# A DLRM tower on one core: the one-table step third in every pair, table splits as two list steps, and a reordered tail

## The chip, the cores and the metric

The kernel runs on one core of a Trainium2 chip. Five engines work side by side, each with an instruction stream of its own: TensorE (PE, with PEld for its weight loads), VectorE (DVE), ScalarE (ACT), GpSimd (POOL) and SyncE (SP), which here only issues DMAs. They wait for one another through semaphores that the kernel sets by hand. The metric is the time of one execution in microseconds.

## The reference

For each of 2048 samples one row is read from each of 26 tables; with a given dense row that makes 27 vectors of 128. All 351 pairwise dot products, behind the dense row, go through two hidden layers and an output column.

```python
e = jnp.stack([tbl_0[ids[:, 0]], ..., tbl_25[ids[:, 25]]], axis=1)
all_vecs = jnp.concatenate([dense_proj[:, None, :], e], axis=1)
interactions = jnp.einsum('bnd,bmd->bnm', all_vecs, all_vecs)
z = jnp.concatenate([dense_proj, interactions[:, rows, cols]], axis=1)   # rows < cols
h = jnp.concatenate([z, dense_proj], axis=1)
h = jnp.maximum(h @ W_top1 + b_top1, 0.0)      # 607 x 512
h = jnp.maximum(h @ W_top2 + b_top2, 0.0)      # 512 x 256
y = h @ W_top3
```

## The kernel before

The batch is cut into 16 tiles of 128 samples, two of them a pair (pairs 0 to 7; a "unit" is the MLP work of one pair). For every pair the 26 table rows come in two ways.

**Ten small tables are selected.** They lie whole in SBUF, each as a high and a low part (hi, lo) whose sum is the table. Four steps serve a pair: three of three tables (8 selects each) and the one-table step (10 selects). A select multiplies a one-hot matrix, built by VectorE from the ids (L690), with hi and with lo (L446): 6 matmuls in a three-table select, 2 in a one-table select. VectorE has three buffers for one-hots, so it builds the one three selects ahead, and only after TensorE has used up the buffer. `bank_s` is four PSUM banks, two to a step; ScalarE evicts a step into `vecs` (evict), and a step waits for the eviction of the step two before it. `SELECTIONS` is the order of the steps. Table k is split by ScalarE (hi, L561) and then by VectorE (lo = raw - hi, L676); the raw buffers are three, so SyncE loads table k + 3 only after lo of table k.

**Sixteen tables are gathered** by GpSimd, one indirect DMA for a tile and a table (L419), in four groups of four a tile. A group is transposed by TensorE into the single bank `bank_t` (L461) and stored by ScalarE; the next group waits for that store.

**Products** of a tile are 8 pieces of 32 small matmuls (L477), into `bank_g`; after four pieces a "copy" by ScalarE (L561) and VectorE (L701) takes them to `products`. When both halves of a tile are copied, SyncE packs them by 12 small DMAs (L330) into `packed`, from where ScalarE and VectorE split them again (packed_hi, packed_lo, L709) for the first layer: hidden1 in 4 parts of 9 matmuls and a dense part (L496, L485), each followed by a relu on ScalarE (L634); hidden2 in 2 halves (L538), each followed by the output on VectorE (L732, L734). `bank_m` is a single bank: a part of hidden1 waits for the relu of the part before. A few last uses have other banks (`AFTER_GROUPS`, `LAST_USES`). The pack of the last two tiles goes by SyncE and GpSimd together into a part of `vecs`.

**The order is one list**, `PLAN`. Every engine runs through it and executes its own share of each step, in order. `weave` puts other steps behind the n-th select of a stretch; most of them come as a `clump(t, g)`: group g of tile t, two product pieces of tile t - 1, at times a copy, and parts of hidden1 and hidden2 of earlier units. The first half of pair i carries the clumps of tile 2i - 1, the second half those of tile 2i. In pairs 2 and 7 (`THIRD`) the one-table step is third of four, elsewhere it is last. Behind the last select the tail of the list is written out by hand.

## Time and profile before

| | |
|---|---|
| runs | 383.57, 381.69, 384.06 us (median 383.57) |
| profiled execution | 381.76 us |
| its span, first to last instruction | 380.0 us |
| busy: PE / DVE / ACT / POOL | 91% / 56% / 50% / 71% |
| mean granted clock of TensorE | 0.991 |
| matmuls | 6144, of them 4096 products |
| chain that ended last | PE 79%, DMA 6%, DVE 6%, ACT 3% |

The span is what the trace covers; 1.8 us of the profiled execution lie outside it. Times in the trace count from the span's start. In its views a bracket behind a row gives the idle time before it and who ended it; "issue" is idle time for which the trace shows no cause. Matmuls overlap in the array: each row lasts longer than the distance to the next.

### The profile page before, as it was taken

Reading aid. Unit: us, or ns where it says so; the run is one execution under the profiler, and the core shown is the slowest. Engines: PE = TensorE matmul, PEld = TensorE weight load, DVE = VectorE, ACT = ScalarE, POOL = GpSimd, SP = SyncE. Lnnn points to the kernel's source line nnn. Section 1 sums busy time; section 2 is a strip of 40 time slices with the busy share of each in tenths; the row PEclk is TensorE's granted clock in tenths of the full one; section 3 lists DMA queues with packets and bytes.
Section 4 is the critical chain, followed back from the end, with each engine's and each line's share of the span. In section 5 each row is a group of like instructions: output and inputs, shape, how many; then the busy total and the mean of one; then the engine's idle time right before and its main releaser. Section 6 shows DMA issues by size and latency. Waiting matters only on the chain.

```text
span 380.0 us, 13890 instructions
## 1 busy us (share of the span) xinstructions
PE 345.6 (91%) x6144; PEld 311.6 (82%) x6144; DVE 213.0 (56%) x422; ACT 191.8 (50%) x324; POOL 270.6 (71%) x276
## 2 busy tenths in 40 slices
PE   0588889989889999999999999999999999997986
PEld 0588878878778989888997899888998899885766
DVE  2589789735464565465644576465644576434132
ACT  2254645647454566263555465362566464564521
POOL 5787777777777778777777777777877777773130
PEclk9999999998999999999999999999999999999899
DMA  7989745442443332334333432343433433321010
GB/s 218 249 203 273 215 109 143 142 86 68 116 103 97 77 106 72 99 103 109 79 71 98 115 110 72 83 120 85 100 70 98 114 81 93 74 69 39 15 22 1
DMA packets 23927, 39.88 MB, mean 105 GB/s; under 512 B 6602, under 2 KB 14906, under 8 KB 23868
## 3 DMA queue, kind: packets, MB, share of 16 engines
q0 software_dynamic: 8576, 16.89, 17.7%
q1 hardware_dynamic: 11260, 13.20, 14.0%
q10 hardware_dynamic: 4032, 8.91, 8.1%
q8 instruction: 48, 0.79, 0.8%
q14 instruction: 11, 0.09, 0.1%
HBM read 35.87 MB, written 0.01 MB: 94 GB/s over the span
## 4 chain that ended last, share of the span: by engine, by line
PE 79%; DMA 6%; DVE 6%; ACT 3%; SPq 3%; issue 2%; ACTq 0%; DVEq 0%
PE bank_s L446 40%; PE bank_g L477 13%; PE bank_m L496 8%; PE bank_t L461 7%; PE bank_m L538 5%; DMA products<-in_tbl 4%; PE bank_m L485 3%; SPq L330 2%; DVE lo L676 2%; DVE onehot L690 2%; ACT vecs L561 1%; ACT hi L561 1%; DMA vecs<-products 1%; PE bank_s L538 1%; PE bank_s L496 1%
## 5 line engine op out<-in xcount | busy, mean ns | idle before, releaser
L419 POOL DMA_INDIRECT gathered<-in_tbl,ids_all x256 | 262.8, 1027 | 79.8 <-issue 77.7
L446 PE MATMUL bank_s<-onehot,hi 125*128 125x256 f32 x656 | 176.5, 306 | 19.3 <-DVE lo L676 13.4
L446 PE MATMUL bank_s<-onehot,lo 125*128 125x256 f32 x656 | 164.8, 286 | 0.1
L690 DVE TENSOR_SCALAR onehot<-spread,row 125x768 fp32r<-125x768 int32 (+1 forms) x246 | 128.3, 556 | 63.8 <-PE bank_s L446 55.8
L446 PEld LDWEIGHTS bank_s<-onehot,hi 125*128 125x128 f32 x656 | 126.8, 193 | 27.4 <-issue 12.0
L446 PEld LDWEIGHTS bank_s<-onehot,lo 125*128 125x128 f32 x656 | 127.6, 195 | 0.4
L561 ACT ACTIVATE vecs<-bank_t 128x512 f32<-128x512 f32 x64 | 77.9, 1218 | 56.3 <-PE bank_t L461 47.6
L701 DVE COPY products<-bank_g 26x416 f32<-26x416 f32 x64 | 37.7, 589 | 57.2 <-PE bank_g L477 47.0
L477 PEld LDWEIGHTS bank_g<-vecs 128*26 128x26 f32 x4096 | 47.0, 104 | 23.5 <-issue 22.1
L477 PE MATMUL bank_g<-vecs 128*26 128x26 f32 x4096 | 58.6, 192 | 7.1 <-issue 5.0
L561 ACT ACTIVATE vecs<-bank_s 128x256 f32<-128x256 f32 (+1 forms) x112 | 48.4, 610 | 12.6 <-PE bank_s L446 12.2
L561 ACT ACTIVATE products<-bank_g 26x416 f32<-26x416 f32 x64 | 33.0, 515 | 19.1 <-PE bank_g L477 15.5
L634 ACT ACTIVATE hidden<-bank_m,small 128x256 f32<-128x256 f32 x28 | 13.3, 473 | 57.4 <-PE bank_m L485 57.4
L461 PE MATMUL bank_t<-ident,gathered 128*128 128x128 f32 x256 | 39.4, 277 | 0.0
L461 PEld LDWEIGHTS bank_t<-ident,gathered 128*128 128x128 f32 x256 | 31.2, 143 | 2.9 <-issue 0.2
L496 PE MATMUL bank_m<-packed_hi,w_hi 128*128 128x256 f32 (+2 forms) x84 | 25.4, 303 | 3.8 <-DVE packed_lo L709 3.6
L538 PE MATMUL bank_m<-w_sb,hidden 128*128 128x256 f32 x104 | 25.8, 391 | 0.6 <-ACT hidden L634 0.6
L496 PE MATMUL bank_m<-packed_hi,w_lo 128*128 128x256 f32 (+2 forms) x84 | 24.2, 288 | 0.0
L496 PE MATMUL bank_m<-packed_lo,w_hi 128*128 128x256 f32 (+2 forms) x84 | 24.1, 286 | 0.0
L538 PEld LDWEIGHTS bank_m<-w_sb,hidden 128*128 128x128 f32 x104 | 18.7, 190 | 3.6 <-ACT hidden L634 1.0
L496 PEld LDWEIGHTS bank_m<-packed_hi,w_hi 128*128 128x128 f32 (+2 forms) x84 | 16.4, 196 | 5.3 <-issue 3.5
L732 DVE TENSOR_TENSOR bank_m<-bank_m,hidden 128x256 f32<-128x256 f32 x13 | 5.6, 433 | 23.6 <-PE bank_m L538 23.6
(51 smaller groups left out, 178.3 us busy)
## 6 DMA issues: line engine op xcount, KB each, us to landing
spread<-in_ids_select ACTq DMA_DIRECT2D x20, 384.0 KB
gathered<-in_tbl,ids_all POOLq DMA_INDIRECT x256
products<-in_tbl SPq DMA_DIRECT2D x9, 448.0 KB
dense<-in_dense_t SPq DMA_DIRECT2D x8, 128.0 KB, 3.8
spread<-in_ids_select ACTq DMA_DIRECT2D x7, 128.0 KB
packed<-products SPq DMA_DIRECT2D x14, 64.0 KB
spread<-in_ids_select SPq DMA_DIRECT2D x2, 384.0 KB
products<-in_w_pairs SPq DMA_DIRECT2D x1, 768.0 KB, 4.7
```

Source lines behind the costliest of these rows:

```text
L330: return engine.dma_start(to[row:row + (n1 - n0) * (m1 - m0), k, s * P:(s + 1) * P], products(t)[n0:n1, m0 - 1:m1 - 1, :])
L419: pool.indirect_dma_start(out=gathered[:, t % 2, SLOT_OF_GROUP[g] + j, :], out_offset=None, in_=tables[f - 1][:, :], in_offset=bass.Indire ...
L446: last = nc.tensor.matmul(dst[:, at:at + COLS], part[0:SEL_P, c * D:(c + 1) * D], onehot[0:SEL_P, number % HOT_SLOTS, j * COLS:(j + 1) * C ...
L461: last = nc.tensor.transpose(bank_t[:, j * P:(j + 1) * P], gathered[:, t % 2, SLOT_OF_GROUP[g] + j, :], ident[:, :])
L477: last = nc.tensor.matmul(bank_g[h][32 * j:32 * j + N_PER, r * N_PER:(r + 1) * N_PER], vecs[:, t % VEC_SLOTS, b, 0:N_PER], vecs[:, t % VEC ...
L485: return nc.tensor.matmul(mlp_bank(use_of(unit, c))[:, 0:COLS], w1_dense[:, c * P:(c + 1) * P], dense[:, unit % DENSE_SLOTS, :], start=fir ...
L496: last = nc.tensor.matmul(dst[:, 0:COLS], w[0:rows, k, c * P:(c + 1) * P], x[0:rows, k, :], start=start and n == 0, stop=stop and n == 2)
L538: last = nc.tensor.matmul(mlp_bank(use)[:, 0:H2], hidden[:, k, half * P:(half + 1) * P], w2_sb[:, k, :], start=k == 0, stop=k == HC1 - 1)
L561: return nc.scalar.activation(dst, src, ACT.Copy)
L634: nc.scalar.activation(dst, mlp_bank(use)[:, 0:COLS], ACT.Relu, bias=small[:, col:col + 1]).then_inc(s_m_act, 1)
L690: nc.vector.tensor_scalar(onehot[0:SEL_P, number % HOT_SLOTS, 0:n * COLS].rearrange("p (k b) -> p k b", k=n), ids_of(u, SEL_P), rows[0:SEL ...
L701: last = nc.vector.tensor_copy(products(t)[:, :, b:b + GRAM_ROWS], bank_g[h][32 * j:32 * j + N_PER, 0:GRAM_ROWS * N_PER] .rearrange("p (r ...
```

## The change

No computation is added or taken away. Four things move.

1. `SELECTIONS`: the one-table step (3) is third in every pair from 2 on.
2. The list step ("table", k), in which ScalarE made hi and VectorE lo, is two steps, `table_hi` and `table_lo`, and the lo stands two or more selects behind its hi. Pairs 0 and 1 are woven in one stretch.
3. The clumps of the first half stand behind selects 4, 8, 12, 16 (before 3, 7, 11, 15), those of the second behind 10, 13, 16, 18 (before 2, 5, 8, 18 where the one-table step came last); the copy of the second half of an even tile moves from the third clump behind it to the next clump; splits stand one select later, those of unit 0 four.
4. The tail: the products of tile 13 stand in two clumps instead of four, dense parts and groups in another order, and the last hidden1 part of unit 6 writes `bank_t` too, so that it needs no relu before it.

```diff
-THIRD = (2, PAIRS - 1)
-SELECTIONS += [(i, q) for i in range(2, PAIRS) for q in ([0, 1, 3, 2] if i in THIRD else [0, 1, 2, 3])]
+STEP_ORDER = [0, 1, 3, 2]
+SELECTIONS += [(i, q) for i in range(2, PAIRS) for q in STEP_ORDER]
...
-AFTER_GROUPS = LAST_USES - 1
+AFTER_GROUPS = (LAST_USES - 3, LAST_USES - 1)
...
-    if not second and i >= 2:
+    if t == 4:
+        before = {1: [("hidden1", 0, 0)], 2: [("hidden1", 0, 2)]}.get(g, [])
+        after = {1: [("hidden1", 0, 1)], 2: [("hidden1", 0, 3)], 3: [("hidden2", 0, 0)]}.get(g, [])
+    elif not second and i >= 2:
         before = {0: [("hidden1", i - 2, 1)], 1: [("hidden1", i - 2, 2)], 2: [("hidden1", i - 2, 3)]}.get(g, [])
...
+    if g == 0 and not second and i >= 2:
+        before = [("copy", t - 2, 1)] + before
     mine = products_of(t - 1, (2 * g, 2 * g + 1)) if t else []
-    if g == 0 and not second and i in THIRD:
-        before = [("copy", t - 2, 1)] + before
-    if t and g % 2 and not (g == 3 and second and (t + 1) // 2 in THIRD and i > 0 and t > 1):
+    if t and (g == 1 or g == 3 and (not second or t < 3)):
         mine.append(("copy", t - 1, g // 2))
...
-    out = [("lead",)] + [("table", k) for k in range(3)]
-    out += weave(chunks_of(0, 0) + chunks_of(1, 0),
-                 {5: [("table", 3)], 9: [("table", 4)], 13: [("table", 5)], 16: [("table", 6)]})
...
+    out = [("lead",)] + [(part, k) for k in range(3) for part in ("table_hi", "table_lo")]
+    early = {at: [("table_hi", k)] for at, k in ((4, 3), (8, 4), (12, 5), (16, 6), (20, 7), (24, 8), (29, 9))}
+    early.update({at: [("table_lo", k)] for at, k in ((6, 3), (10, 4), (14, 5), (18, 6), (22, 7), (27, 8), (33, 9))})
...
+        first = {4 * g + 4: clump(t - 1, g) for g in range(NGROUPS)}
+        second = {at: clump(t, g) for g, at in enumerate((10, 13, 16, 18))}
...
-            first = {at: clump(t - 1, g) for g, at in enumerate((3, 7, 11, 15))}
-            first.update({12 + k: [step] for k, step in enumerate(split_of(i - 2))})
-            second = {at: clump(t, g) for g, at in enumerate((2, 5, 8, 18))}
+            for k, step in enumerate(split_of(i - 2)):
+                first[13 + k] = [step]
         if i == last:
-            second = {10: [("copy", t - 2, 1), ("hidden1", i - 2, 1), ("group", t, 0)] + products_of(t - 1, (0, 1)),
-                      12: [("hidden1", i - 2, 2), ("group", t, 1)] + products_of(t - 1, (2, 3)) + [("copy", t - 1, 0)],
-                      14: [("hidden1", i - 2, 3), ("group", t, 2)] + products_of(t - 1, (4, 5)),
-                      16: products_of(t - 1, (6, 7)) + [("copy", t - 1, 1)],
+            second = {10: [("copy", t - 2, 1), ("group", t, 0)] + products_of(t - 1, (0, 1)) + [("hidden1", i - 2, 1)]
+                      + products_of(t - 1, (2, 3)) + [("copy", t - 1, 0)],
+                      13: [("group", t, 1)] + products_of(t - 1, (4, 5)) + [("hidden1", i - 2, 2)]
+                      + products_of(t - 1, (6, 7)) + [("copy", t - 1, 1)],
+                      16: [("hidden1", i - 2, 3), ("group", t, 2)],
                       18: [("group", t, 3), ("hidden2", i - 2, 0)]}
...
-    out += split_of(unit) + [("hidden1", unit, 0), ("group", t, 2), ("hidden1", unit, 1), ("group", t, 3)]
-    out += [("hidden1", unit, 2)]
-    for g in range(NGROUPS):
-        out += products_of(t, (2 * g, 2 * g + 1)) + {1: [("copy", t, 0)], 3: [("copy", t, 1)]}.get(g, [])
-        out += [("dense", last, g + 1)] if g < 3 else []
-    out += [("hidden1", unit, 3), ("last_split", 0), ("hidden2", unit, 0), ("hidden2", unit, 1), ("last_split", 1)]
+    out += split_of(unit) + [("group", t, 2), ("dense", last, 1), ("hidden1", unit, 0), ("group", t, 3)]
+    out += [("hidden1", unit, 1)] + products_of(t, (0, 1)) + [("dense", last, 2)] + products_of(t, (2, 3))
+    out += [("copy", t, 0), ("dense", last, 3)] + products_of(t, (4, 5)) + [("hidden1", unit, 2)]
+    out += products_of(t, (6, 7)) + [("copy", t, 1), ("hidden1", unit, 3), ("last_split", 0)]
+    out += [("hidden2", unit, 0), ("hidden2", unit, 1), ("last_split", 1)]
...
-                if c > 0:
+                if use in AFTER_GROUPS:
+                    pe.wait_ge(s_t_act, TILES * NGROUPS)
+                elif c > 0:
                     pe.wait_ge(s_m_act, unit * HC1 + c)
...
-                        pe.wait_ge(s_m_act, unit * HC1 + (HC1 if use < LAST_USES else k + 1))
+                        ready = HC1 if unit < PAIRS - 2 else max(k + 1, HC1 - 1) if unit < PAIRS - 1 else k + 1
+                        pe.wait_ge(s_m_act, unit * HC1 + ready)
```

How the rows of three places stand before and after (line numbers are each kernel's own, so the same line reads L690 and L694).

VectorE at the start, tables 3 to 6, before: lo is the table's low part, onehot a one-hot for a select of three tables, "x4" four in a row.

```order
L690 TENSOR_SCALAR onehot<-spread,row 125x768 x5
L676 TENSOR_TENSOR lo<-products,hi 125x1024
L690 TENSOR_SCALAR onehot<-spread,row 125x768 x4
L676 TENSOR_TENSOR lo<-products,hi 125x1024
L690 TENSOR_SCALAR onehot<-spread,row 125x768 x4
L676 TENSOR_TENSOR lo<-products,hi 125x1024
L690 TENSOR_SCALAR onehot<-w_sb,row 125x768 x3
L676 TENSOR_TENSOR lo<-products,hi 125x1024
```

The same place after:

```order
L694 TENSOR_SCALAR onehot<-spread,row 125x768 x6
L680 TENSOR_TENSOR lo<-products,hi 125x1024
L694 TENSOR_SCALAR onehot<-spread,row 125x768 x4
L680 TENSOR_TENSOR lo<-products,hi 125x1024
L694 TENSOR_SCALAR onehot<-spread,row 125x768 x3
L694 TENSOR_SCALAR onehot<-w_sb,row 125x768
L680 TENSOR_TENSOR lo<-products,hi 125x1024
L694 TENSOR_SCALAR onehot<-w_sb,row 125x768 x4
L680 TENSOR_TENSOR lo<-products,hi 125x1024
```

Each lo now stands one to three one-hots later in VectorE's order.

VectorE from the splits of a unit (packed_lo) to the second copy of the odd tile, in the first half and the beginning of the second half of pair 3, before (COPY is a copy of products, 125x256 a one-hot of the one-table step):

```order
L709 TENSOR_TENSOR packed_lo<-packed,packed_hi 123x256
L690 TENSOR_SCALAR onehot<-spread,row 125x768
L701 COPY products<-bank_g 26x26x16 x2
L690 TENSOR_SCALAR onehot<-spread,row 125x768 x6
L701 COPY products<-bank_g 26x26x16 x2
L690 TENSOR_SCALAR onehot<-spread,row 125x256 x10
L690 TENSOR_SCALAR onehot<-spread,row 125x768 x3
L701 COPY products<-bank_g 26x26x16 x2
```

And after:

```order
L713 TENSOR_TENSOR packed_lo<-packed,packed_hi 123x256
L694 TENSOR_SCALAR onehot<-spread,row 125x256 x8
L694 TENSOR_SCALAR onehot<-spread,row 125x768 x3
L705 COPY products<-bank_g 26x26x16 x2
L694 TENSOR_SCALAR onehot<-spread,row 125x768 x3
L705 COPY products<-bank_g 26x26x16 x2
L694 TENSOR_SCALAR onehot<-spread,row 125x768 x5
L705 COPY products<-bank_g 26x26x16 x2
```

The first COPY of each, the even tile's second half, has moved behind the one-table step's one-hots, and the three copies stand closer to one another.

ScalarE in the tail, from the splits of unit 6 on, before (hidden is a relu, vecs<-bank_t the store of a group):

```order
L561 ACTIVATE packed_hi<-packed 123x256
L634 ACTIVATE hidden<-bank_m,small 128x256
L561 ACTIVATE vecs<-bank_t 128x4x128
L634 ACTIVATE hidden<-bank_m,small 128x256
L561 ACTIVATE vecs<-bank_t 128x4x128
L634 ACTIVATE hidden<-bank_m,small 128x256
L561 ACTIVATE products<-bank_g 26x26x16 x4
L634 ACTIVATE hidden<-bank_m,small 128x256
```

And after:

```order
L565 ACTIVATE packed_hi<-packed 123x256
L565 ACTIVATE vecs<-bank_t 128x4x128
L638 ACTIVATE hidden<-bank_m,small 128x256
L565 ACTIVATE vecs<-bank_t 128x4x128
L638 ACTIVATE hidden<-bank_m,small 128x256
L565 ACTIVATE products<-bank_g 26x26x16 x2
L638 ACTIVATE hidden<-bank_m,small 128x256
L565 ACTIVATE products<-bank_g 26x26x16 x2
L638 ACTIVATE hidden<-bank_t,small 128x256
```

The last two groups each come one relu earlier, the third relu stands between the two copies of tile 15, and the fourth reads bank_t.

## Rows read from the trace of the kernel before

**Rows 1.** The page's first part, busy time of the engines.
```profile
PE 345.6 (91%) x6144; PEld 311.6 (82%) x6144; DVE 213.0 (56%) x422; ACT 191.8 (50%) x324; POOL 270.6 (71%) x276
```

**Rows 2.** Waits over the whole span: us in total, times, the longest.
```profile
POOL gathered L419 <- issue: 77.7, 255, 0.3
...
PEld bank_g L477 <- issue: 22.1, 97, 0.5
...
PE bank_s L446 <- DVE lo L676: 13.4, 3, 10.7
```

**Rows 3.** Pieces of the chain that ended last: start, us, what.
```profile
110.91 2.16 PE bank_s L446 x18
...
317.65 4.08 PE bank_s L446 x26
...
337.73 0.63 SPq L330
```

**Rows 4.** Timeline of VectorE, 15 to 54: start, us, what, idle before.
```profile
22.14 2.53 DVE L690 TENSOR_SCALAR onehot<-spread,row 125x768 fp32r<-125x768 int32 x4
25.26 1.23 DVE L676 TENSOR_TENSOR lo<-products,hi 125x1024 fp32r<-125x1024 f32 x1 [0.58 <-ACT hi L561]
...
39.30 1.23 DVE L676 TENSOR_TENSOR lo<-products,hi 125x1024 fp32r<-125x1024 f32 x1 [0.91 <-ACT hi L561]
...
49.81 1.49 DVE L676 TENSOR_TENSOR lo<-hidden,hi 125x1280 fp32r<-125x1280 f32 x1 [1.16 <-ACT hi L561]
```

**Rows 5.** Timeline of TensorE, matmuls behind early waits.
```profile
27.07 0.38 PE L446 MATMUL bank_s<-onehot,hi 125*128 125x256 f32 x1 [1.13 <-DVE onehot L690]
...
51.89 0.39 PE L446 MATMUL bank_s<-onehot,hi 125*128 125x256 f32 x1 [1.75 <-DVE onehot L690]
...
54.14 0.28 PE L446 MATMUL bank_s<-onehot,hi 125*128 125x256 f32 x1
...
105.42 0.36 PE L496 MATMUL bank_m<-packed_hi,w_hi 128*128 128x256 f32 x1 [0.93 <-DVE packed_lo L709]
```

**Rows 6.** Timeline of ScalarE, three of its table splits.
```profile
24.14 2.03 ACT L561 ACTIVATE hi<-products 125x1024 fp32r<-125x1024 f32 x2
...
38.20 1.06 ACT L561 ACTIVATE hi<-products 125x1024 fp32r<-125x1024 f32 x1 [1.54 <-DMA products<-in_tbl]
...
48.44 1.33 ACT L561 ACTIVATE hi<-hidden 125x1280 fp32r<-125x1280 f32 x1
```

**Rows 7.** Timeline of TensorE: one clump's products, and the last group.
```profile
280.27 0.73 PE L477 MATMUL bank_g<-vecs 128*26 128x26 f32 x64
...
354.78 0.60 PE L461 MATMUL bank_t<-ident,gathered 128*128 128x128 f32 x4
```

**Rows 8.** Timeline of weight loads, the second clump's products of tile 9.
```profile
242.18 0.46 PEld L477 LDWEIGHTS bank_g<-vecs 128*26 128x26 f32 x45 [0.17 <-issue]
243.10 0.18 PEld L477 LDWEIGHTS bank_g<-vecs 128*26 128x26 f32 x8 [0.47 <-issue]
243.81 0.16 PEld L477 LDWEIGHTS bank_g<-vecs 128*26 128x26 f32 x5 [0.53 <-issue]
```

**Rows 9.** Timeline of SyncE: the pack of tile 8, the packs of 12 and 13.
```profile
234.16 8.94 SPq L330 DMA_DIRECT2D packed<-products  x12
...
324.27 22.42 SPq L330 DMA_DIRECT2D packed<-products  x24
```

**Rows 10.** More pieces of the chain that ended last, in the tail.
```profile
346.05 2.00 DMA packed<-products
...
349.62 1.31 PE bank_m L496 x9
...
363.48 3.94 DMA vecs<-products
```

**Rows 11.** Busy time by stretch; behind POOL the granted clock, DMA share, GB/s.
```profile
350.50:354.50 4.00, 4.00 (x20) 3.60 (x19) 0.00 (x0) 1.67 (x2) 2.60 (x5) 0.57 0.31 47
```

**Rows 12.** GpSimd's last gather, and its queue's packets from 345.0 to 345.8.
```profile
343.11 0.94 POOL L419 DMA_INDIRECT gathered<-in_tbl,ids_all  x1 [0.30 <-issue]
...
q0 software_dynamic: 17, 0.01, 5.8%
```

More of the change, by code:

```diff
@@ L130, in clump @@
         after = {0: [("hidden2", i - 2, 1)]}.get(g, [])
-    if not second and i >= 2:
+    if t == 4:
+        before = {1: [("hidden1", 0, 0)], 2: [("hidden1", 0, 2)]}.get(g, [])
+        after = {1: [("hidden1", 0, 1)], 2: [("hidden1", 0, 3)], 3: [("hidden2", 0, 0)]}.get(g, [])
+    elif not second and i >= 2:
         before = {0: [("hidden1", i - 2, 1)], 1: [("hidden1", i - 2, 2)], 2: [("hidden1", i - 2, 3)]}.get(g, [])
-        if t == 4 and g == 0:
-            before = [("hidden1", 0, 0)]
-            after = [("hidden1", 0, 1)]
-        if g == 3:
-            after = [("hidden2", i - 2, 0)]
+        after = {3: [("hidden2", i - 2, 0)]}.get(g, [])
+    if g == 0 and not second and i >= 2:
+        before = [("copy", t - 2, 1)] + before
     mine = products_of(t - 1, (2 * g, 2 * g + 1)) if t else []
-    if g == 0 and not second and i in THIRD:
-        before = [("copy", t - 2, 1)] + before
-    if t and g % 2 and not (g == 3 and second and (t + 1) // 2 in THIRD and i > 0 and t > 1):
+    if t and (g == 1 or g == 3 and (not second or t < 3)):
         mine.append(("copy", t - 1, g // 2))
@@ L160, in plan @@
     last = PAIRS - 1
-    out = [("lead",)] + [("table", k) for k in range(3)]
-    out += weave(chunks_of(0, 0) + chunks_of(1, 0),
-                 {5: [("table", 3)], 9: [("table", 4)], 13: [("table", 5)], 16: [("table", 6)]})
-    out += weave(chunks_of(0, 1) + chunks_of(1, 1),
-                 {3: [("table", 7)], 4: clump(0, 0), 7: [("table", 8)], 8: clump(0, 1), 12: clump(0, 2), 15: clump(0, 3)})
-    out += weave(chunks_of(0, 2) + chunks_of(0, 3), {2: [("table", 9)]}) + [("w1",)]
+    out = [("lead",)] + [(part, k) for k in range(3) for part in ("table_hi", "table_lo")]
+    early = {at: [("table_hi", k)] for at, k in ((4, 3), (8, 4), (12, 5), (16, 6), (20, 7), (24, 8), (29, 9))}
+    early.update({at: [("table_lo", k)] for at, k in ((6, 3), (10, 4), (14, 5), (18, 6), (22, 7), (27, 8), (33, 9))})
+    for at, step in ((20, clump(0, 0)), (24, clump(0, 1)), (28, clump(0, 2)), (31, clump(0, 3))):
+        early[at] = early.get(at, []) + step
+    out += weave(chunks_of(0, 0) + chunks_of(1, 0) + chunks_of(0, 1) + chunks_of(1, 1) + chunks_of(0, 2) + chunks_of(0, 3),
+                 early) + [("w1",)]
     out += weave(chunks_of(1, 2) + chunks_of(1, 3), {1: clump(1, 0), 4: clump(1, 1), 7: clump(1, 2), 18: clump(1, 3)})
@@ L505, in hidden1_part @@
                         pe.wait_ge(s_w1_lo, 1)
-                if c > 0:
+                if use in AFTER_GROUPS:
+                    pe.wait_ge(s_t_act, TILES * NGROUPS)
+                elif c > 0:
                     pe.wait_ge(s_m_act, unit * HC1 + c)
@@ L528, in hidden2_part @@
                     pe.wait_ge(s_w2, 16)
-                if use == AFTER_GROUPS:
-                    pe.wait_ge(s_t_act, TILES * NGROUPS)
-                elif half > 0 and use < LAST_USES:
+                if half > 0 and unit < PAIRS - 2:
                     pe.wait_ge(s_m_dve, unit * HALVES + half)
@@ L650, in _ @@
                     load_spread(act, *step[1:])
-                elif step[0] == "table":
+                elif step[0] == "table_hi":
                     split_table(*step[1:])
@@ L740, in _ @@
                     build(CHUNKS_BEFORE[u] + c + HOT_SLOTS)
-                elif step[0] == "table":
+                elif step[0] == "table_lo":
                     split_table(*step[1:])
```

7 lines of the change are left out of this document (3 added, 4 removed).

## The prediction

> **What bounds the kernel now.** I read the page first. TensorE is busy 91% of the span, VectorE and ScalarE have room at 56% and 50%, GpSimd stands between [rows 1]. So a gain can only come out of TensorE's idle time, and the next question is who ends it. The view of waits says so by pairs of engines [rows 2]: TensorE stood 13.4 us for VectorE's table splits (10.7 of it in one piece, the start of the kernel), and its weight loads for the products stood 22.1 us in 97 pieces for nothing that the trace can name ("issue"). The row of the gathers is no wait on anybody: GpSimd's 256 gathers have 0.30 us of issue between them, 77.7 us in 255 gaps, none longer than 0.3 us. GpSimd never waits for TensorE; the gathers run at their own pace and end when they end. I keep that for the end of the argument.
>
> Then I went through TensorE's instructions in the order of the list and looked for steps that take longer than their kind. A one-hot matmul starts every 0.12 us (18 of them in 2.16 us, [rows 3]), so a three-table step costs 0.72 us. Four kinds of hole remain.
>
> **Early holes.** VectorE builds the one-hots 0.63 us apiece (four in 2.53 us) and splits tables in one queue. It stood idle before three splits, 0.58, 0.91 and 1.16 us, each time for ScalarE's half of the same table [rows 4]. Behind each split the one-hots queue, and TensorE stands for them: 1.13 us before the matmul at 27.07 and 1.75 us before that at 51.89 [rows 5]. ScalarE was late in the first case because table 4 stood behind the eviction of the first step, in the third because table 9 stood behind a group's store and an eviction; in the second (38.20) it waited 1.54 us for the table's DMA [rows 6].
>
> **The first split of packed.** At 105.42 TensorE had waited 0.93 us for packed_lo [rows 5], and it waited again for the second and the third chunk; against the 1.4 us that a hidden1 part takes elsewhere this one cost about 2.1 us more.
>
> **Holes inside the products.** 64 products take 0.73 us undisturbed [rows 7]. Those of tile 9 from 242.18 on came in pieces: 45 loads, 0.47 us of nothing, 8 loads, 0.53 us of nothing, 5 loads, and so on, 1.5 us lost [rows 8]. No semaphore stands in that code. What the places have in common is SyncE: every clump with such a loss lies in the time in which SyncE issues its 12 pack DMAs, here 234.16 to 243.10 [rows 9], or within a microsecond behind. I found 1.5 us lost in the second clump of tiles 5, 7 and 9, 8.2 us after the pack began, and 0.2 to 0.5 us in most others under a pack; clumps outside a pack lost nothing.
>
> **The tail.** The chain of waits at the end [rows 10] goes through the pack of tile 13, which lands at 348.05; TensorE stands 2.3 us for it, and for 3.4 us after that it runs at the lower of its two clocks, 1.2 instead of 2.4 GHz (granted 0.57 in the mean from 350.5 to 354.5, [rows 11]), at 0.21 instead of 0.12 us a matmul. After the last products at 362.2 nothing is left but latency: copies, a DMA of 3.94 us, splits, 24 + 16 matmuls: 17.8 us to the end.
>
> **The change part by part.** No instruction is added or removed; all is order, one PSUM bank, and waits.
>
> Early. Table 4's hi now stands ahead of the eviction, table 9's ahead of a store and an eviction, and each lo two steps behind its hi, so that VectorE builds one-hots meanwhile. I ran the new order by hand from these durations (0.63 a build, 1.23 a split, 0.72 a step, a build only when the one-hot three before it is used up). The split of table 5 still ends at 30.1, so that table 8 still lands at 38.2 and ScalarE's store of group (0, 1) behind it still ends near 40.4; TensorE then waits 0.6 us for that store instead of 1.3 for a one-hot. It begins the one-table step at 50.9 instead of 54.1 [rows 5]. Gain 3.0 us (the three idle times alone are 2.65). Bounds: 1.2, if only the last hold goes; 3.6.
>
> Pair 2. hidden1(0, 0) moves one clump later, but so do the splits before it (behind one-hot steps 11 to 13 instead of 7 to 9), and ScalarE now has a copy, a group's store and an eviction ahead of them. I get packed_lo complete at about 109.8 with TensorE arriving at 107.65: 1.4 us lost instead of 2.1. Gain 0.6, between -0.5 and 1.
>
> Pairs 3 to 6. The one-table step goes third and the copy of the even tile's second half moves from its own clump to behind that step. VectorE then finishes that copy about 6.0 us after the one-table step begins, as in pair 7 now, where the one-table step began at 318.3 (0.7 us into the piece from 317.65, [rows 3]) and the pack at 324.27 [rows 9]. The pack of the even tile thus starts 2.7 us later than today, by my count, against TensorE's work: the next tile's first clump lies just before it, the second 4 to 5 us into it instead of 8.2, the third near its end. The case nearest to that is pair 7, where those clumps, 4.0 and 8.7 us into the pack, lost 0.4 and 0.1 us. So three losses of 1.5 become 0.4 to 0.6; pair 6, which had only 0.3, loses a bit. The odd tile's pack meets clumps one step further on (4 and 8 instead of 3 and 7), no change that I can price. Gain 2.5 us. Bounds: -1, if the clumps at 4 to 5 us meet what tile 9's met, and 5, if all goes.
> Cover elsewhere in the pair: the eviction of the second step now stands on ScalarE behind a relu and a store, and ends about 6.3 us after that step; the first instruction that needs it is the fourth step's first matmul, at 8.9 us. I cost it at nothing; the margin is 2.6 us.
>
> Tail. With products 13 in two clumps the pack of tile 13 is free to start when that of tile 12 is issued: 6.0 + 9.3 us behind the start of pair 7's second half (a pack takes 8.9 us, that one a little more), instead of 19.5 (337.7 against 318.3, [rows 3]). It lands before TensorE needs it. The 2.3 us go, the 3.4 us of low clock behind them (1.3 us lost), and about 1 us in which hidden1(6, 1) and hidden2(6, 0) waited for a relu, since the last hidden1 of unit 6 now writes bank_t. Gain 4.6, between 3 and 5.5.
>
> Sum on TensorE's side: 3.0 + 0.6 + 2.5 + 4.6 = 10.7, that is 380.0 - 10.7 = 369.3 us of span.
>
> **What takes its place.** The last gather is issued at 343.11 + 0.94 = 344.05 and the gathers' queue is empty at about 345.8 [rows 12]. Its transposes, group (15, 3), start at 354.78 today [rows 7]: 8.9 us to spare. By the sum above TensorE would be there at about 343: too early by 2 to 3 us. GpSimd, which waits for nobody, does not get faster. Behind that group stand, now and then, the same steps: hidden1(6, 1) and (6, 2), all products of tile 15, the three dense parts (today 354.6 to 362.2; I get 7.9 us), then the 17.8 us of latency. 345.8 + 7.9 + 17.8 = 371.5 us. The later of 369.3 and 371.5 counts: a span of 371.5, 8.5 us less. The profiled execution took 381.76 us in all, 1.8 more than its span and 1.8 under the median of 383.57; I apply the difference to the median: 375.1, and write 375.4 for the little that never closes up.
>
> The Trainium skill ("Runtime: NRT & Kernel Launch", Instruction fetch mechanics) says that an engine's instructions come in blocks of 256 by its own DMA queue and that crossing a block costs little, mostly hidden. By that page the holes in the products are not fetch and should not be counted on either way; the sum without their term would be 371.8 instead of 369.3, and the result the same, since 371.5 and 371.8 nearly tie.
>
> **Rivals.**
> 1. *The low clock moves to the end.* TensorE will stand 2 to 3 us for the last gathers, as it stood 2.3 before the fall at 350.5. If it falls behind group (15, 3), the last chain pays what pair 6 paid and some matmuls more, 1.3 to 1.8 us: 373.1 of span, 377. For it: the one case in the tail. Against: the wait comes in two pieces, before groups (15, 2) and (15, 3). Chance 0.15.
> 2. *TensorE's side stays the bound.* The holes of the products merely move, and the early gain is 2 rather than 3: 380 - (2 + 0 - 1 + 4) = 375 of span, 378.6. Chance 0.17.
> 3. *Little comes of it.* Only the last early hold goes (1.2), pair 2 and the products each lose 1, the tail gains 3: 380 - 2.2, 381.4, within 1%. Or TensorE stands elsewhere for a third of what it saves. For it: a list this dense has hidden ties everywhere, and I followed them. Chance 0.13.
> 4. *Slower.* The eviction of the second step is later on ScalarE than I count, in each of the five pairs 3 to 7, and the fourth step's first matmul waits for it. Each microsecond beyond the margin of 2.6 costs 5 us; from 1.7 beyond (4.3 later than counted) the change gains nothing, from 2.5 it is slower by over 1%, 388. For it: ScalarE's idle time is made of waits like this. Against: it needs an error as large as all the work that I count there, a relu, a store and the eviction. Chance 0.04.
> 5. *The forecast*: gathers bound, 374 to 376.5. Chance 0.51.
>
> **How the numbers follow.** 1% is 3.8 us, about what a measurement of this kernel can tell from no change. Faster by more than that: 0.51 + 0.15 + 0.17 = 0.83. Within: 0.13. Slower: 0.04. The range holds cases 5, 1 and 2 and reaches down by 2.5 us, for gathers that end a little earlier: 372.8 to 379.8.
>
> **What would show it.** In the new profile: no idle time of VectorE for ScalarE's hi behind 20 us (right) or as now (wrong); the one-table step of pair 0 at 51 instead of 54; issue waits before the product loads of 22.1 us falling by 2 to 4, with none of 0.5 us twice in a row in pairs 3 to 5; no 2.3 us before hidden1(6, 0); and above all a wait of bank_t's transposes for DMA gathered in tile 15, with the last gather still issued near 343. If that wait is missing and the time is 376 or more, TensorE's side was misjudged; if the gathers end elsewhere than 344, the floor was. A new wait of a one-hot matmul for ScalarE's vecs in each pair would be case 4.

## The result and the profile after

The changed kernel takes 371.85 us (median of 4 runs, 367.8 to 372.45) against 382.63 us before (4 runs, 381.05 to 384.06). The ratio is 0.970, with a 95% interval of 0.961 to 0.978; here and below such a ratio is worked out from fast runs alone and is not the quotient of the two medians. On two other occasions (e0 and e9 below) the same kernel gave 371.48 against 381.09 (0.973, 0.968 to 0.978) and 370.54 against 382.38 (0.970, 0.965 to 0.975). So it is faster by 10 to 12 us. The forecast was 375.4, its range 372.8 to 379.8: right in sign, and 3.5 us too slow.

The profiled execution of after: 372.44 us, span 370.6. Its page and its waits, answering [rows 1] and [rows 2]:

```profile
PE 340.2 (92%) x6144; PEld 307.5 (83%) x6144; DVE 215.1 (58%) x422; ACT 191.9 (52%) x324; POOL 263.3 (71%) x276
```

```profile
POOL gathered L422 <- issue: 76.2, 250, 0.3
...
PEld bank_g L480 <- issue: 18.7, 84, 0.5
...
PE bank_s L449 <- DVE lo L680: 14.8, 4, 11.1
```

TensorE's idle time fell. GpSimd's busy time fell too, from 270.6 to 263.3 us, for the same 256 gathers; this bears on the forecast more than any other line. The early splits on VectorE, answering [rows 4], have lost their idle times (start, us, what):

```profile
30.39 1.25 DVE L680 TENSOR_TENSOR lo<-products,hi 125x1024 fp32r<-125x1024 f32 x1
...
48.41 1.49 DVE L680 TENSOR_TENSOR lo<-hidden,hi 125x1280 fp32r<-125x1280 f32 x1
```

The weight loads of tile 9's second clump, answering [rows 8]: one hole of 0.3 us instead of three of some 0.5.

```profile
238.38 0.48 PEld L480 LDWEIGHTS bank_g<-vecs 128*26 128x26 f32 x46 [0.17 <-issue]
239.16 0.27 PEld L480 LDWEIGHTS bank_g<-vecs 128*26 128x26 f32 x18 [0.30 <-issue]
```

The same clump of tile 5 still has them:

```profile
155.19 0.46 PEld L480 LDWEIGHTS bank_g<-vecs 128*26 128x26 f32 x45 [0.17 <-issue]
155.99 0.15 PEld L480 LDWEIGHTS bank_g<-vecs 128*26 128x26 f32 x5 [0.34 <-issue]
156.67 0.19 PEld L480 LDWEIGHTS bank_g<-vecs 128*26 128x26 f32 x8 [0.52 <-issue]
```

The tail: the last gather (GpSimd), answering [rows 12], and its transposes (TensorE), answering [rows 7].

```profile
335.94 0.94 POOL L422 DMA_INDIRECT gathered<-in_tbl,ids_all  x1 [0.30 <-issue]
```

```profile
340.90 0.66 PE L464 MATMUL bank_t<-ident,gathered 128*128 128x128 f32 x4 [0.62 <-ACT vecs L565]
...
344.20 0.60 PE L464 MATMUL bank_t<-ident,gathered 128*128 128x128 f32 x4
```

The last gather is issued 7.2 us earlier than before (335.94 instead of 343.11). It landed at 338.5 and the weight loads of its transposes began at 344.0, so it had 5.5 us to spare, not the 2 to 3 us of waiting that I had forecast. The clock stayed at the upper level, 2.4 GHz, in this execution, at 350.5 too, answering [rows 11] (us; busy of PE, PEld, DVE, ACT, POOL; granted clock; DMA share, GB/s):

```profile
350.50:354.50 4.00, 3.68 (x84) 3.15 (x84) 1.18 (x2) 1.49 (x3) 0.00 (x0) 1.00 0.02 4
```

### The profile page after: what moved, and what is told of

It reads as the page before. It is cut to its first block, busy times and chain, and to the rows that moved or that the text cites. A ratio compares the mean times of both kernels' runs of the same rounds, so it can differ in the third digit from the quotient of the medians.

```text
span 370.6 us, 13890 instructions
## 1 busy us (share of the span) xinstructions
PE 340.2 (92%) x6144; PEld 307.5 (83%) x6144; DVE 215.1 (58%) x422; ACT 191.9 (52%) x324; POOL 263.3 (71%) x276
## 4 chain that ended last, share of the span: by engine, by line
PE 80%; DVE 7%; DMA 6%; ACT 3%; issue 2%; SPq 1%; ACTq 0%; DVEq 0%
PE bank_s L449 40%; PE bank_g L480 14%; PE bank_m L499 8%; PE bank_t L464 7%; PE bank_m L542 6%; DMA products<-in_tbl 5%; PE bank_m L488 3%; DVE onehot L694 3%; DVE lo L680 2%; ACT vecs L565 1%; DMA vecs<-products 1%; PE bank_s L542 1%; PE bank_s L499 1%; DVE products L705 1%; PE bank_s L488 1%
## 5 line engine op out<-in xcount | busy, mean ns | idle before, releaser
L422 POOL DMA_INDIRECT gathered<-in_tbl,ids_all x256 | 255.5, 998 | 79.9 <-issue 76.2
L694 DVE TENSOR_SCALAR onehot<-spread,row 125x768 fp32r<-125x768 int32 (+1 forms) x246 | 129.5, 562 | 61.9 <-PE bank_s L449 53.0
L449 PEld LDWEIGHTS bank_s<-onehot,hi 125*128 125x128 f32 x656 | 126.3, 193 | 25.5 <-issue 11.5
L480 PEld LDWEIGHTS bank_g<-vecs 128*26 128x26 f32 x4096 | 45.4, 103 | 21.0 <-issue 18.7
L480 PE MATMUL bank_g<-vecs 128*26 128x26 f32 x4096 | 56.3, 191 | 4.9 <-issue 3.9
L464 PEld LDWEIGHTS bank_t<-ident,gathered 128*128 128x128 f32 x256 | 30.1, 140 | 4.3 <-ACT vecs L565 1.8
L542 PE MATMUL bank_m<-w_sb,hidden 128*128 128x256 f32 x104 | 25.7, 390 | 0.0
L499 PE MATMUL bank_m<-packed_hi,w_hi 128*128 128x256 f32 (+2 forms) x81 | 23.9, 295 | 1.6 <-DVE packed_lo L713 1.4
L499 PE MATMUL bank_m<-packed_lo,w_hi 128*128 128x256 f32 (+2 forms) x81 | 22.9, 283 | 0.0
L499 PE MATMUL bank_m<-packed_hi,w_lo 128*128 128x256 f32 (+2 forms) x81 | 22.9, 282 | 0.0
L565 ACT ACTIVATE hi<-products 125x1024 fp32r<-125x1024 f32 x9 | 9.5, 1059 | 25.8 <-DMA products<-in_tbl 25.8
```

Of the source, the lines that this page charges most:

```text
L422: pool.indirect_dma_start(out=gathered[:, t % 2, SLOT_OF_GROUP[g] + j, :], out_offset=None, in_=tables[f - 1][:, :], in_offset=bass.Indire ...
L449: last = nc.tensor.matmul(dst[:, at:at + COLS], part[0:SEL_P, c * D:(c + 1) * D], onehot[0:SEL_P, number % HOT_SLOTS, j * COLS:(j + 1) * C ...
L464: last = nc.tensor.transpose(bank_t[:, j * P:(j + 1) * P], gathered[:, t % 2, SLOT_OF_GROUP[g] + j, :], ident[:, :])
L480: last = nc.tensor.matmul(bank_g[h][32 * j:32 * j + N_PER, r * N_PER:(r + 1) * N_PER], vecs[:, t % VEC_SLOTS, b, 0:N_PER], vecs[:, t % VEC ...
L499: last = nc.tensor.matmul(dst[:, 0:COLS], w[0:rows, k, c * P:(c + 1) * P], x[0:rows, k, :], start=start and n == 0, stop=stop and n == 2)
L542: last = nc.tensor.matmul(mlp_bank(use)[:, 0:H2], hidden[:, k, half * P:(half + 1) * P], w2_sb[:, k, :], start=k == 0, stop=k == HC1 - 1)
```

## The experiments

All times are medians. The kernel before was run beside each group of kernels: 381.09 us (23 runs) beside the first four, 381.17 (17) beside the next four, 382.38 (11) and 381.8 (11) beside the last two pairs. Differences are taken to these. In brackets stands the 95% interval of a difference of medians, drawn from the two sets of runs. A moment at which a step "began" is that of its first weight load.

### One part alone

**e1_early** and its opposite **e11_oldearly**, the early part of the list alone and undone:

```diff
-    out = [("lead",)] + [("table", k) for k in range(3)]
+    out = [("lead",)] + [(part, k) for k in range(3) for part in ("table_hi", "table_lo")]
...
+    out += weave(chunks_of(0, 0) + chunks_of(1, 0) + chunks_of(0, 1) + chunks_of(1, 1) + chunks_of(0, 2) + chunks_of(0, 3), early) + [("w1",)]
```

> The kernel before with the early part of the list alone from after (splits of ScalarE and VectorE as separate steps, pairs 0 and 1 woven in one stretch). Theory A (my prediction's term): the one-table step of pair 0 begins 3.0 us earlier (51 instead of 54) and, since nothing behind it stands still for another reason, the time falls by 3.0 us, 379.6. Theory B (from comparing the two profiled executions): the table's DMA sets the start of that step, it begins only 0.7 to 1.8 us earlier and the time falls by 1 to 2 us. Rival C: the lower clock stretch at 84 to 88 us of before is set off by the early waits and goes with them; then a further 1 to 2 us, in all 3 to 4, with TensorE at full clock there. The part from pair 3 on must look as in the kernel before; if the gathers now end at 337 and not 344, their pace is chance.

> The changed kernel with the early part of the list as in the kernel before (undone: splits of ScalarE and VectorE as separate steps, the weaving of pairs 0 and 1). If the early part is worth the same here as alone (2.4 us by e1), 373.5 to 374. Gathers: in the three profiles with the old early part the 64th gather was done 85.0 to 85.8 us after the first, with the new one 82.4 to 83.6 in eight; it must be 85 or more here, if the table splits beside them set this, and the last gather then ends at 342 or later, with TensorE ready for it at 346, so that it does not bind.

e1 took 378.65, 2.4 us less than before (0.8 to 3.8). e11 took 372.95, 1.5 to 2.4 us more than after in its two repetitions. The one-table step of pair 0 began at 52.0 in the mean of ten profiles with the new early part (51.1 to 53.3) and at 54.3 in the mean of four with the old one (53.5 to 55.9). The term of 3.0 was thus too large by some 0.6: TensorE got there at 52, not 50.9. (In the profile of after itself it was 53.3, only 0.7 earlier than the 54.0 of before.) e1 had no stretch at the lower clock at 84 to 88 us, where before had one, and the mean granted clock was 0.994 in its 12 runs against 0.991 in the 23 of before. So rival C of its expectation is not excluded: part of the 2.4 us may be clock. The second expectation of e11 fell: its 64th gather was done 83.8 us after the first, as in kernels with the new early part (82.4 to 83.9), so this part alone does not set the gathers' pace.

**e2_pairs**, the middle alone (pairs 2 to 7, with THIRD made STEP_ORDER; early part and tail as before).

> The kernel before with the middle alone from after: one-table step third in pairs 3 to 6, clumps, copies and splits of pairs 2 to 7 one to four selects later; early part and tail as before. Theory A (my terms): pair 2 gives 0.6, pairs 3 to 6 give 2.5, together 3.1, 379.5. Theory B (from the two profiles): 5 to 7 us, since the holes in the products of pairs 3 to 6 nearly all vanish; issue waits ahead of the products' weight loads near 18.7 instead of 22.1 us, time about 377. Under B the second clump of an odd tile keeps its hole.

375.37: 5.7 us less than before (3.3 to 8.1), where my terms said 3.1. Issue waits ahead of the products' loads were 19.2 us, as theory B said. Its last point failed: the second clumps of tiles 5 to 11 kept no hole of 1.5 us, but lost 0.4 to 0.6 us each.

**e3_tail**, the tail alone.

```diff
-AFTER_GROUPS = LAST_USES - 1
+AFTER_GROUPS = (LAST_USES - 3, LAST_USES - 1)
...
-    out += split_of(unit) + [("hidden1", unit, 0), ("group", t, 2), ("hidden1", unit, 1), ("group", t, 3)]
+    out += split_of(unit) + [("group", t, 2), ("dense", last, 1), ("hidden1", unit, 0), ("group", t, 3)]
```

> The kernel before with the tail alone from after: products of tile 13 in two clumps, groups and dense parts in another order, the last hidden1 of unit 6 in bank_t. Theory A (my term): 4.6 us, 378.0, the wait of 2.3 us for the pack of tile 13 and the low clock behind it gone. Theory B (from the two profiles): about 2 to 3, because group (15, 0) stands behind other holes; 380. Floor theory: the last group waits for its gathers, if they end at 344 as in the profiled execution of before; with this edit alone TensorE comes to it at about 350, so no wait of group (15, 3) for DMA.

379.48 (372.57 to 381.78): 1.6 us less than before, with a wide interval (0.3 to 3.7), where my term said 4.6. The times are no firm measure of this part: ten of the 12 lie between 378.31 and 381.78, and two, 375.41 and 372.57, far below. By these two alone the gain would be 7 us. The profiles say more. In them, the second half of pair 7 to the end takes 61.7 to 62.8 us with the old tail (three profiles) and 59.0 to 60.8 with the new one (seven): 2.5 us in the mean.

**e0_after**, the changed kernel again.

> The changed kernel once more, unchanged, beside the three parts. If the three terms add up, its gain is the sum of theirs within 2 us. The gathers: if their end at 337 is a result of the change, it is there again within 1 us, and the executions of the three partial kernels that leave pairs 3 to 6 as before show 344; if it is chance, it lies anywhere between 336 and 345 in all of them.

371.48, 9.6 us less than before (7.9 to 11.6). The parts give 2.4 + 5.7 + 1.6 = 9.8, unrounded: they add up, as far as intervals this wide can tell. The gathers do not repeat within 1 us, so their end at 337 is not simply a result of the change; whether it is chance alone is taken up below. GpSimd's last gather and TensorE's last transposes in this profile:

```profile
339.25 0.94 POOL L422 DMA_INDIRECT gathered<-in_tbl,ids_all  x1 [0.30 <-issue]
```

```profile
344.92 0.60 PE L464 MATMUL bank_t<-ident,gathered 128*128 128x128 f32 x4
```

Issued at 339.25 here and at 335.94 in the first profile of the same kernel. It landed at 342.7, 2.0 us ahead of its transposes.

### Is there a floor?

**e6_late**, four small DMAs ahead of the gathers of tile 15:

```diff
+                if t == TILES - 1:
+                    for k in range(4):
+                        pool.dma_start(pause[0:4, :], small_cols[0:4, 0:4]).then_inc(s_pause, 16)
+                        pool.wait_ge(s_pause, 16 * (k + 1))
```

> The changed kernel with four small DMAs, one waited for after the other, on GpSimd ahead of the gathers of tile 15, some 8 to 10 us. Nothing is left out. Floor theory (the mechanism of my prediction, with the slack measured in the two profiled executions of after, 5.5 and 2.0 us between the landing of the last gather and its transposes): the time rises by the delay less 2 to 5.5 us, by 3 to 8 us, and the trace shows TensorE or its weight loads waiting for gathered in tile 15. Rival: the transposes are held by the store of the group before and not by the gathers, and the time stays within 1 us.

378.17, 6.7 us above e0. GpSimd stood 8.1 us, and TensorE now waits (waits over the whole span, and its last transposes):

```profile
PE bank_t L470 <- DMA gathered<-in_tbl,ids_all: 12.8, 4, 8.8
```

```profile
350.12 0.63 PE L470 MATMUL bank_t<-ident,gathered 128*128 128x128 f32 x4 [1.77 <-DMA gathered<-in_tbl,ids_all]
```

The last gather landed at 350.0 and the span ended at 375.9: 25.9 us behind, against 25.7 in my working (7.9 + 17.8). So the mechanism is real, and its length was right.

**e8_moved**, two steps moved so that TensorE comes earlier:

```diff
-        before = {1: [("hidden1", 0, 0)], 2: [("hidden1", 0, 2)]}.get(g, [])
-        after = {1: [("hidden1", 0, 1)], 2: [("hidden1", 0, 3)], 3: [("hidden2", 0, 0)]}.get(g, [])
+        before = {2: [("hidden1", 0, 1)], 3: [("hidden1", 0, 3)]}.get(g, [])
+        after = {1: [("hidden1", 0, 0)], 2: [("hidden1", 0, 2)], 3: [("hidden2", 0, 0)]}.get(g, [])
...
-    out += split_of(unit) + [("group", t, 2), ("dense", last, 1), ("hidden1", unit, 0), ("group", t, 3)]
+    out += split_of(unit) + [("dense", last, 1), ("group", t, 2), ("hidden1", unit, 0), ("group", t, 3)]
```

> The changed kernel with two steps moved: hidden1(0, 0) stands behind group (4, 1) and its products instead of ahead of them (the parts behind it one place later each), and the dense part 1 of the last unit ahead of group (15, 2) instead of behind it. Theory: in all four profiles of kernels with the new middle, hidden1(0, 0) was entered 0.6 us early and then stood 0.9 us for packed_lo; 1.9 us of other work ahead of it takes 1.0 to 1.5 us away, and the 0.7 us that TensorE stands ahead of group (15, 2) falls by 0.3. The time then falls by 1.3 to 1.8 us against after, to about 370, still above the floor that the gathers set (their last landing at 338.5 to 342.7 plus 26.3 us, 365 to 369 of span, 367 to 371 in all). Rival: hidden2(0, 0) or a relu now waits instead, or the gathers are the bound in half of the executions; within 0.7 us of after.

> The changed kernel once more beside e8, unchanged: 371.5 within 0.7 us, the last gather landing between 338.5 and 343, before its transposes.

e8 370.81, e9 370.54: no difference. TensorE, in the profile of e8, reached group (15, 1) at 334.6, against 338.2 in that of e9. Of these 3.6 us it lost 2.4 at the next two groups and 1.2 behind them; right behind the wait the clock was at its lower level, 1.2 GHz (transposes, then busy time by stretch, columns as above):

```profile
337.89 0.63 PE L464 MATMUL bank_t<-ident,gathered 128*128 128x128 f32 x4 [1.21 <-DMA gathered<-in_tbl,ids_all]
342.27 1.00 PE L464 MATMUL bank_t<-ident,gathered 128*128 128x128 f32 x4 [2.18 <-DMA gathered<-in_tbl,ids_all]
```

```profile
342.40:345.80 3.40, 3.40 (x15) 2.92 (x14) 0.00 (x0) 1.18 (x1) 1.39 (x3) 0.50 0.09 15
```

This is what I had forecast, with rival 1 on top, in a kernel that is a little quicker on TensorE's side. In e9 the last gather landed at 341.2 and had 2.0 us to spare again.

**e10_ahead**, e8 with work put into that wait:

```diff
-    out += split_of(unit) + [("dense", last, 1), ("group", t, 2), ("hidden1", unit, 0), ("group", t, 3)]
-    out += [("hidden1", unit, 1)] + products_of(t, (0, 1)) + [("dense", last, 2)] + products_of(t, (2, 3))
-    out += [("copy", t, 0), ("dense", last, 3)] + products_of(t, (4, 5)) + [("hidden1", unit, 2)]
+    out += split_of(unit) + [("dense", last, 1), ("group", t, 2), ("hidden1", unit, 0), ("dense", last, 2)]
+    out += [("hidden1", unit, 1), ("dense", last, 3), ("group", t, 3)] + products_of(t, (0, 1, 2, 3))
+    out += [("copy", t, 0)] + products_of(t, (4, 5)) + [("hidden1", unit, 2)]
```

> e8 with hidden1(6, 1) and the dense parts 2 and 3 of the last unit ahead of group (15, 3), in the time in which TensorE stood 2.7 us for the last gathers. Floor theory: in e8 the last gather landed at 342.1 and 26.3 + 1.0 us followed, the 1.0 for the low clock behind the wait; with 2.1 us of work fewer behind the landing and no low clock 342.1 + 24.3 = 366.4 of span, 368.2 in all, 2.5 us faster than e8 and after. Rival: hidden1(6, 1) waits for the relu of hidden1(6, 0), 0.8 to 1.0 us, and the later store of group (15, 3) holds something behind it, so that only 1 us or less is gained, 369.8 to 371.

370.15 (368.45 to 372.71): 0.4 to 1.7 below the three medians of after, which no interval here separates. In its profile the gathers were early enough, but the products of tile 15 now stood for the store of group (15, 3) (their weight loads 1.5 us), with nothing left to do meanwhile. The rival held. None of these versions clearly beats the changed kernel.

### What makes the holes in the products?

**e7_phase**, the clumps of the first half of pairs 3 to 6 back behind selects 3, 7, 11, 15:

```diff
-        first = {4 * g + 4: clump(t - 1, g) for g in range(NGROUPS)}
+        first = {4 * g + (4 if i == last else 3): clump(t - 1, g) for g in range(NGROUPS)}
...
-                first[13 + k] = [step]
+                first[(13 if i == last else 12) + k] = [step]
```

> The changed kernel with one part undone: in the first half of pairs 3 to 6 the clumps stand again behind selects 3, 7, 11, 15 and the splits one select earlier. My prediction priced this shift at nothing. Theory A (it is nothing): time within 1 us of after. Theory B (the clump behind select 3 now falls into the pack of the odd tile, as in the kernel before, where the products of tiles 6, 8, 10 and 12 lost 0.8 to 0.9 us each and in after 0 to 0.2): 2.5 to 3.5 us slower than after, all of it in the products of the even tiles.

374.84, 3.4 us above e0 (1.1 to 5.1): theory B in size, though not in place alone. I call "lost" what a run of 64 product matmuls takes, first start to last end, beyond 0.73 us. The products of tiles 6 to 12 (even) lost 1.8 us, against 0.2 to 0.9 in after, e0, e8, e9 and e10; those of tiles 5 to 11 (odd) 5.1, against 3.7 to 5.0. In the kernel before it was 3.7 and 6.1. The weight loads of tile 6's second clump in e7, and in after:

```profile
174.74 0.71 PEld L480 LDWEIGHTS bank_g<-vecs 128*26 128x26 f32 x54 [0.17 <-issue]
175.64 0.20 PEld L480 LDWEIGHTS bank_g<-vecs 128*26 128x26 f32 x10 [0.18 <-issue]
```

```profile
176.25 0.80 PEld L480 LDWEIGHTS bank_g<-vecs 128*26 128x26 f32 x64 [0.17 <-issue]
```

SyncE's pack of tile 5 lasts to 174.5 in e7 and to 175.7 in after; the clump begins 0.2 us behind it in e7 and 0.5 us behind it in after.

The products are only half of what e7 costs. From group (7, 0) to group (13, 0), with the six matmuls that e7 has more in this stretch taken off, its profile is 4.0 us longer than that of e0: 1.8 within the products, 0.9 between them and the step behind, 1.5 in the selects, less 0.2 elsewhere. Of the selects' part, 1.2 us are longer waits of their weight loads for one-hots. The edit moves splits and copies too, and no run takes these apart. Between before and after the same stretch is cleaner: 4.6 us shorter, 4.0 of them within the products.

**e4_rows** and **e5_few**, packs with the bytes taken away and with the DMAs taken away:

```diff
             k, row, (n0, n1, m0, m1) = PLACED[n]
+            if 2 <= t < TILES - 2:
+                n1, m1 = n0 + 1, m0 + 1
```

```diff
-                for n in range(len(PLACED)):
+                for n in range(len(PLACED) if t < 2 else 1):
```

> The changed kernel, but from tile 2 to 13 each of the 12 pack DMAs of a tile takes one row of 512 bytes instead of its whole block (left out: the other rows, so the hidden layers read stale products). SyncE still issues 12 DMAs a tile. Theory A (the holes in the products come from SyncE's issuing): the products still lose 14 to 16 us over the kernel, in pieces of 0.5 to 0.6 us, time 370 to 372. Theory B (they come from the bytes that the packs move): the holes vanish from tile 3 on, products lose under 6 us, time about 363.

> The changed kernel, but from tile 2 to 13 only one pack DMA a tile is issued, whole, and not 12 (left out: eleven twelfths of the packs). Both theories on the holes expect them gone from tile 3 on: products lose under 6 us over the kernel instead of 14 to 16, issue waits ahead of the products' weight loads near 11 us, the weight loads' own small gaps, time 362 to 364. If the holes stay, SyncE's packs have nothing to do with them and I only saw them side by side.

e4 took 370.57, e5 370.53. Waits ahead of the products' loads from 100 to 330 us, in after, e4 and e5 in this order (in e0 11.5 us):

```profile
PEld bank_g L480 <- issue: 12.0, 56, 0.5
```

```profile
PEld bank_g L482 <- issue: 9.4, 51, 0.4
```

```profile
PEld bank_g L483 <- issue: 7.9, 45, 0.3
```

With one DMA a tile the products of tiles 3 to 13 lose 4.3 us. With all twelve, in the other profiles with the new middle, they lose 7.5 to 10.7, but in one (e6) only 5.1, so the sum alone does not separate them well. The long holes do. Of idle times over 0.25 us between two loads of such a run, tiles 3 to 13 have 4 to 11 in each of the twelve profiles with whole packs (9 in after, 9 in e0, 4 in e6), 2 in e4, and none in e5. So the packs make the long holes; the short ones, of 0.1 to 0.2 us, are there without them too. Whether the packs' number or their bytes count stays open: e4, with all twelve DMAs but few bytes, has few long holes and yet loses 7.6 us.

My time for e5 was wrong, 370.53 instead of 362 to 364, and it is the best witness that a floor exists. TensorE reached group (15, 1) 5.7 us earlier than in after, and stood:

```profile
337.31 1.09 PE L467 MATMUL bank_t<-ident,gathered 128*128 128x128 f32 x4 [2.73 <-DMA gathered<-in_tbl,ids_all]
342.45 0.63 PE L467 MATMUL bank_t<-ident,gathered 128*128 128x128 f32 x4 [1.18 <-DMA gathered<-in_tbl,ids_all]
```

It landed at 342.3, and the span ended at 368.7, 26.4 later. The Trainium skill ("Runtime: NRT & Kernel Launch", Instruction fetch mechanics) calls the cost of crossing a block of instructions mostly hidden. No run here shows what the loads stand for. Long holes come several in a row within a few loads, and, tile 15 aside, only during a pack or within 1.5 us behind one.

## Why the prediction was wrong

**The step that failed is the floor.** "GpSimd, which waits for nobody, does not get faster": it waits for nobody, but its gathers do not all take the same time. Of 0.94 us each at the least, 256 of them came to 262.8 us busy in the profile of before and to 255.5 in that of after, and the last gather was done at 344.0 and 336.9. In the eleven other profiles in which nothing delays GpSimd it was done at 338.8 to 343.6; that of the same kernel, three times, at 336.9, 338.8 and 340.2. I took one execution's end for a constant and let 345.8 + 7.9 + 17.8 = 371.5 overrule the sum of 369.3. The mechanism was sound: where TensorE did stand for the last gathers, in e5 and e6, 26.4 and 25.9 us followed the last landing to the end of the span. But in after the landings at 338.5, 342.7 and 341.2 put that floor at 365 to 369 of span, under TensorE's 369.4 to 371.1, and TensorE's side was the bound. The same profile could have warned: GpSimd's mean gather was 1.03 us where the least was 0.94, and time above a minimum is time that can vary. The range reached down by only 2.5 us for "gathers that end a little earlier", while that excess was 21 us in all and 14 in the profile of after.

How much of the earlier end is the change's doing and how much is scatter stays open. The two profiles of kernels that have both the early part and the middle as before (before itself and e3) are the two latest, 344.0 and 343.6; the eleven in which one of them or both are new lie at 336.9 to 340.7. That looks like an effect of the order. But there is one profile of each, and three profiles of one kernel differ by 3.3 us. The excess has a place: in each of the 14 profiles the 38 to 48 gathers that no VectorE instruction overlaps took 5 to 9 ns more than 0.944 us in the mean, and those that overlap a one-hot build of 125x768 took 83 (after) to 132 ns more (before), 12.0 and 19.9 us in sum. So "waits for nobody" did not mean "depends on nobody", and my argument needed the second. The overlap is in the rows; that the builds slow the gathers is an inference, which no run tested.

**TensorE's sum was nearly right, by errors that cancel.** It said a span of 369.3; the executions of after had 370.6, 370.6, 366.0 and 369.4. With 1.8 us outside the span and 1.8 for the median it would have given 372.9 against 371.85. Its terms:

| term | forecast | measured |
|---|---|---|
| early | 3.0 | 2.4 (e1; 0.8 to 3.8) |
| pair 2 and pairs 3 to 6 | 0.6 + 2.5 | 5.7 (e2; 3.3 to 8.1) |
| tail | 4.6 | 1.6 (e3; 0.3 to 3.7), 2.5 by the profiles |
| sum | 10.7 | 9.6 to 11.8 |

- *Early.* The idle times of VectorE went, as forecast. (50.9 instead of 54.1 is 3.2 and not the 3.0 that went into the sum.) Waits for one-hots remain, such as this one of TensorE's in after, which my working had not:

```profile
28.53 0.39 PE L449 MATMUL bank_s<-onehot,hi 125*128 125x256 f32 x1 [0.55 <-DVE onehot L694]
```

- *Pair 2.* I forecast that hidden1(0, 0) would lose 1.4 instead of 2.1 us; it lost 1.5 (0.6 ahead of its first matmul, 0.9 between its parts), in after, e0, e7, e9 and e11 alike. About right.
- *Pairs 3 to 6.* Mis-sized because of the sentence "no change that I can price": moving the odd tiles' clumps from selects 3 and 7 to 4 and 8 goes with a gain in the even tiles' products, which lost 3.7 us in before and 0.4 in after. e7 undoes the move and costs 3.4, about half of it in products. The three losses of 1.5 us came down as forecast in part: they were 1.4, 0.4 and 0.4 in after, 1.4, 0.4 and 1.2 in e0, and 0.4 each in e9.
- *Tail.* The wait of 2.3 us for the pack of tile 13 and the low clock behind it went, in every profile of the new tail that did not wait for gathers. Three sizes were off. Between the last products of tile 14 and the next step TensorE lost 2.4 us in before and 0.7 in after: it now waits for ScalarE's store of the group before (the 0.62 us ahead of 340.90, above), so 1.7 of the 2.3 came in. hidden1(6, 0) behind it still stands for packed_lo:

```profile
342.61 0.35 PE L499 MATMUL bank_m<-packed_hi,w_hi 128*128 128x256 f32 x1 [0.62 <-DVE packed_lo L713]
```

  That takes another 0.6 away. And what I had booked as 1.3 for the clock and 1 for relus was, in the groups and hidden1 parts of this stretch, 1.6 to 1.7 us lost in the three profiles of the old tail and 0.2 to 0.3 in e3, e0 and after: 1.4, not 2.3. Together 1.7 - 0.6 + 1.4 = 2.5, what the profiles give. The holes in the products of tiles 13 and 14 are no part of it: 2.2 to 2.9 us with the old tail, 1.8 to 3.8 in the seven profiles with the new one.

**Rivals.** Rival 1, the low clock behind a wait for gathers, did not occur in after and did in e8. Rival 2, TensorE's side bound, is what happened, but with its holes smaller and not moved, so nearly 7 us faster than I priced it. Little and slower (rivals 3 and 4) did not come: no fourth step waited for vecs.

**The sign** was right for the reason given: TensorE lost less time at the start, in the products and in the tail. That the total came within 1% of the forecast is in part luck, since the terms erred both ways. A small part of the miss is the offset of single executions to medians (the profiled execution of before lay 0.9 under its median of 382.63, that of after 0.6 over its own).

## What to carry to other kernels

A floor set by an engine that waits for nobody is only as firm as its instruction times, and these can change with what runs beside them: look at how far their mean lies above their least, and give the floor that width before letting it overrule a sum. Where holes lie beside another queue's activity, price every step's distance to that activity, in both directions, also for steps that the change moves by one place. And a faster engine is worth something only down to the next floor: e5 and e8 took 4 to 6 us off TensorE's way to the last groups and gained under 1 us.

## What the runs showed that I had not expected

- The gathers: 256 equal instructions took 255.5 to 262.8 us. Single ones stood out beside other large VectorE operations too: one of 2.2 us at 59.9 in before, beside the 1.76 us in which VectorE makes w_lo, has its like of 1.5 us at 59.8 in after. I haven't shown the cause; e11 speaks against the table splits alone.
- TensorE's granted clock was at its lower level for some stretch in eleven of the fourteen profiles, not counting what lies behind the last group of matmuls. With the old tail it came in the tail, behind the wait for the pack, in three profiles of three; with the new tail in e5, e6 and e8, at a wait for the last gathers, and in none of the eight others. In e0, e4, e5, e9 and e10 it came at 94.5 to 96.7, right behind 2.2 to 2.4 us of holes in one clump of tile 2 (in e3, with as much there, only at 105.3, behind a wait of 0.9 us for packed_lo); in after, where that clump lost 1.0, it didn't. In before it fell at 84.6, behind 1.7 us of holes in a clump of tile 1, while e7 had 1.6 there and no fall; in e2 it fell at 54.7, behind a wait of 1.75 us for a one-hot that before had too, without a fall. So the same idle time did not always bring it. Between 84.6 and 88.0 in before:

```profile
84.60:88.00 3.40, 3.40 (x76) 3.02 (x75) 1.31 (x3) 1.35 (x2) 2.76 (x3) 0.50 0.24 62
```

This stretch of 3.4 us held 76 matmuls, the same stretch of after, at the upper level, 141. Half the clock for 3.4 us lowers the mean over a span of 380 by 0.0045. Over all runs that mean was 0.991 in before beside e0 and 0.992 beside e9; in e0 and e9 themselves it was 0.996 and 0.997. So after has about one such stretch less. Among the 62 runs of before, 0.0045 more clock goes with 1.3 us less time. From this I estimate that some 1.5 us of the gain of 10 to 12 come with the clock; no run here separates them from the three parts.
